# The residual stays in SBUF, and the last norm runs inside the feed-forward's last turn

## What was changed

The write stage writes its result into a tensor that lives on through the feed-forward, and still stores it to memory. The feed-forward turns the tiles straight from that tensor, with three buffers in PSUM in place of two. The first turn's sums are copied over the residual; the others are added. In the last turn the order of the products is changed, the sums are scaled by s_down in place (tiles 4 to 7 first without the last turn's products), and the residual is added from memory by accumulating DMAs that GpSimd issues. Statistics follow on VectorE, the root on GpSimd, the normalisation on ScalarE, and the stage of its own is gone. The first turn is peeled off the loop. The core of the diff:

```diff
-def cross_write(nc, mem, sem, C, X, scratch):
+def cross_write(nc, mem, sem, C, X, scratch, x2):
-        h = [sb(f"h_pair{p}", [P, 2, D], F32) for p in range(PAIRS)]
+        h = [x2[:, 2 * p:2 * p + 2, :] for p in range(PAIRS)]
...
-        G = [ps(f"G{t}", [P, SEQ], F32) for t in range(2)]
-        U = [ps(f"U{t}", [P, SEQ], F32) for t in range(2)]
+        GU = [ps(f"ffn_GU{t}", [P, 2 * SEQ], F32) for t in range(2)]
+        G, U = [t[:, 0:SEQ] for t in GU], [t[:, SEQ:2 * SEQ] for t in GU]
         Y = [ps(f"Y{r}", [P, D], F32) for r in range(2)]
+        XT = (Y[0], Y[1], GU[1])
...
+        LAST = TURNS - 1
+        LAST_ORDER = (0, 2, 1, 3)
+        SCALED = (0, 1, 2, 3, 4, 5, 6, 7)
+        s_down = raw[:, 0, 0, :].bitcast(F32)
+        scaled = {t: raw[:, s, m, :].bitcast(F32) for t, (s, m) in zip(range(NT // 2, NT), WEIGHTS[1:])}
+        s_down_loaded, x2_added = sem("s_down_loaded"), [sem(f"x2_added{t}") for t in range(NT)]
...
-                for s, m in WEIGHTS[:2]:
-                    load_w(0, s, m)
-                for t in range(IN, NT):
-                    sp.wait_ge(x2_turned, t - IN + 1)
-                    sp.dma_start(x2_t[t % IN], scratch["x2"][t]).then_inc(x2_loaded[t % IN], 16)
-                for s, m in WEIGHTS[2:]:
+                for s, m in WEIGHTS:
                     load_w(0, s, m)
                 for s in range(2):
                     load_s(0, s)
...
 
+                sp.wait_ge(w_lo, 6 * LAST + 1)
+                sp.dma_start(s_down, X["s_down"]).then_inc(s_down_loaded, 16)
+                for t in range(NT):
+                    sp.wait_ge(o_ready, t + 1)
+                    sp.dma_start(out[t], acc[:, t, :]).then_inc(stored, 16)
+                sp.wait_ge(stored, 16 * NT)
+
...
-                pool.memset(acc[:, :, :], 0.0).then_inc(acc_zero, 1)
+                order = Chain(pool, pool_order, 1 + 3 * NT)
+                order(pool.memset(minus[:, :], -1.0))
+
+                def add_x2(t, n):
+                    pool.wait_ge(acc_scaled, n)
+                    pool.dma_start(acc[:, t, :], scratch["x2"][t], accum_op=ALU.add).then_inc(x2_added[t], 16)
+
+                def scale_and_shift(t):
+                    pool.wait_ge(stats_ready, t + 1)
+                    order(pool.tensor_tensor(shift[:, t:t + 1], mv[:, t, 0:1], minus[:, :], ALU.mult))
+                    order(pool.tensor_tensor(rstd[:, t:t + 1], mv[:, t, 1:2], C.eps[:, 0:1], ALU.add))
+                    order(pool.tensor_tensor(rstd[:, t:t + 1], rstd[:, t:t + 1], C.half[:, 0:1], ALU.pow))
+                    pool.tensor_tensor(shift[:, t:t + 1], shift[:, t:t + 1], rstd[:, t:t + 1], ALU.mult
+                                       ).then_inc(rstd_ready, 1)
+
+                for n, t in enumerate(SCALED):
+                    add_x2(t, n + 1)
+                for t in range(NT):
+                    scale_and_shift(t)
+                order.full()
 
...
-                def turn(i, last):
+                def turn_x2(t):
+                    if t >= 3:
+                        pe.wait_ge(x2_lo, t - 2)
+                    for c in range(KC):
+                        last = pe.transpose(XT[t % 3][:, c * P:(c + 1) * P], acc[:, t, c * P:(c + 1) * P], C.ident[:, :])
+                    last.then_inc(x2_turned, 1)
+
+                def turn(i):
                     for s in range(2):
                         present = whether_lower(i, s)
                         pe.wait_ge(w_lo, 6 * i + 2 * s + 2)
                         if s == 0:
                             pe.wait_ge(total_read, 3 * i + 1)
+                        if isinstance(i, int) and s == 0:
+                            pe.wait_ge(x2_lo, NT // 2)
                         chosen(present, lambda lower: gate_up_half(i, s, 0, lower))
+                        if isinstance(i, int) and s == 0:
+                            pe.wait_ge(x2_lo, NT)
                         if s == 0:
                             pe.wait_ge(added, NT * i + 1)
                         total_of(i, s + 1)
...
+                def last_turn(i):
+                    present = [None] * 3
+                    for s in range(2):
+                        present[s] = whether_lower(i, s)
+                        pe.wait_ge(w_lo, 6 * i + 2 * s + 2)
+                        if s == 0:
+                            pe.wait_ge(total_read, 3 * i + 1)
+                        else:
+                            pe.wait_ge(h_ready, 4 * i + 1)
+                        chosen(present[s], lambda lower: gate_up(i, s, 0, lower))
+                        if s == 0:
+                            pe.wait_ge(added, NT * i + 1)
+                        total_of(i, s + 1)
+                    present[0] = whether_lower(i, 0)
+                    chosen(present[0], lambda lower: gate_up(i, 0, 1, lower))
+                    present[2] = whether_lower(i, 2)
+                    pe.wait_ge(total_read, 3 * (i + 1))
+                    pe.wait_ge(h_lo, 4 * i + 2)
+                    chosen(present[2], lambda lower: [down(i, t, lower, False) for t in range(4)])
+                    present[1] = whether_lower(i, 1)
+                    pe.wait_ge(h_ready, 4 * i + 3)
+                    chosen(present[1], lambda lower: gate_up(i, 1, 1, lower))
+                    present[2] = whether_lower(i, 2)
+                    pe.wait_ge(h_lo, 4 * i + 4)
+                    chosen(present[2], lambda lower: [down(i, t, lower, False) for t in range(4, NT)])
+
                 for t in range(NT):
-                    pe.wait_ge(x2_loaded[t % IN], 16 * (t // IN + 1))
-                    if t >= 2:
-                        pe.wait_ge(x2_lo, t - 1)
-                    for c in range(KC):
-                        last = pe.transpose(Y[t % 2][:, c * P:(c + 1) * P], x2_t[t % IN][:, c * P:(c + 1) * P],
-                                            C.ident[:, :])
-                    last.then_inc(x2_turned, 1)
-                pe.wait_ge(ones_made, 1)
-                total_of(0, 0)
-                pe.wait_ge(x2_lo, NT)
-                with pe.Fori(0, TURNS - 1) as i:
-                    turn(i, False)
-                turn(TURNS - 1, True)
+                    turn_x2(t)
+                    if t == 4:
+                        pe.wait_ge(ones_made, 1)
+                        total_of(0, 0)
+                turn(0)
+                with pe.Fori(1, LAST) as i:
+                    turn(i)
+                last_turn(LAST)
 
...
+                def normalise(t):
+                    act.wait_ge(rstd_ready, t + 1)
+                    act.activation(acc[:, t, :], acc[:, t, :], ACT.Identity, scale=rstd[:, t:t + 1],
+                                   bias=shift[:, t:t + 1]).then_inc(o_ready, 1)
 
...
                 def add(i, t):
                     dve.wait_ge(down_done, NT * i + t + 1)
-                    dve.tensor_tensor(acc[:, t, :], acc[:, t, :], Y[t % 2][:, :], ALU.add).then_inc(added, 1)
-
-                def turn(i, last):
+                    if isinstance(i, int):
+                        dve.tensor_copy(acc[:, t, :], Y[t % 2][:, :]).then_inc(added, 1)
+                    else:
+                        dve.tensor_tensor(acc[:, t, :], acc[:, t, :], Y[t % 2][:, :], ALU.add).then_inc(added, 1)
+
...
+                chain = Chain(dve, dve_order, NT + NT // 2)
+
+                def scale(t):
+
+                    dve.wait_ge(s_down_loaded, 16)
+                    dve.tensor_tensor(acc[:, t, :], acc[:, t, :], s_down, ALU.mult).then_inc(acc_scaled, 1)
+
+                def finish_sum(t):
+                    dve.wait_ge(down_done, NT * LAST + t + 1)
+                    dve.tensor_tensor(acc[:, t, :], acc[:, t, :], Y[t % 2][:, :], ALU.add).then_inc(added, 1)
+                    dve.wait_ge(added, NT * LAST + t + 2)
+                    scale(t)
+
+                def finish_scaled(t):
+                    dve.wait_ge(down_done, NT * LAST + t + 1)
+                    dve.tensor_tensor(scaled[t], Y[t % 2][:, :], s_down, ALU.mult).then_inc(added, 1)
+                    dve.wait_ge(added, NT * LAST + t + 2)
+                    dve.wait_ge(x2_added[t], 16)
+                    chain(dve.tensor_tensor(acc[:, t, :], acc[:, t, :], scaled[t], ALU.add))
+
+                def statistics(t):
+                    dve.wait_ge(x2_added[t], 16)
+                    dve.bn_stats(stats[:, t, 0, :], acc[:, t, 0:SEQ])
+                    chain(dve.bn_stats(stats[:, t, 1, :], acc[:, t, SEQ:D]))
+                    stand(dve, dve_waits_met)
+                    dve.bn_aggr(mv[:, t, :], stats[:, t, :, :]).then_inc(stats_ready, 1)
+
+                def last_turn(i):
+                    for n in (2, 3):
+                        split(i, n)
+                    for pos, n in enumerate(LAST_ORDER[:2]):
+                        gated(i, pos, n)
+                        read_total(i, 1 + pos)
+                        gated_lower(i, pos, n)
+                        if pos == 0:
+                            for k in (4, 5):
```

(113 more changed lines are left out.)

56 lines of the change are left out of this document (7 added, 49 removed).

## The computation

```python
# x2 is the normalised output of the cross block, (1024 rows, 1024)
g = (x2 @ w_gate.T) * s_gate            # weights are int32 in -127..127, 2752 wide
u = (x2 @ w_up.T) * s_up
y = ((silu(g) * u) @ w_down.T) * s_down
out = layernorm(x2 + y)                 # (r - mean) / sqrt(var + 1e-5), no gain
```

## The kernel as it stood

| | us |
|---|---|
| time, median of three runs (lowest to highest) | 1839.03 (1837.67 to 1840.03) |
| the profiled execution's own time | 1835.37 |
| its span | 1833.6 |
| TensorE busy over the span | 1535.2 (84%) |
| VectorE busy over the span | 1047.1 (57%) |
| TensorE busy between 1734 and 1782 | 45.62 of 48.00 |
| TensorE busy between 1790 and 1834 | 0.00 of 44.00 |

### One profiled run, no edit

The page is one execution under the profiler, slowest core; times in us unless marked ns, Lnnn a source line. Parts: engine busy times, 40 slices in busy tenths (PEclk is TensorE's granted clock), DMA queues, the critical chain, the costliest instruction groups (busy, mean ns, idle before and its releaser), DMA issues. The chain is left out here.

```text
span 1833.6 us, 26063 instructions
## 1 busy us (share of the span) xinstructions
PE 1535.2 (84%) x8898; PEld 1158.6 (63%) x8898; DVE 1047.1 (57%) x2288; ACT 632.3 (34%) x1520; POOL 458.2 (25%) x559
## 2 busy tenths in 40 slices
PE   5899989999984899639896797844999999999980
PEld 4677767777762677525553565633777777777760
DVE  2354544555464366426664857564666666666647
ACT  3344444444352111125553655533222222222210
POOL 1343443445342244215551001101000000000007
PEclk9999999999985899756766888976999999999995
DMA  4101101110003755241206211006122222222014
GB/s 161 35 1 58 59 15 47 59 59 1 24 24 106 220 154 166 86 126 43 74 13 244 54 24 46 23 23 230 58 69 69 69 69 70 69 71 70 30 34 162
DMA packets 75480, 138.19 MB, mean 75 GB/s; under 512 B 8790, under 2 KB 47720, under 8 KB 74600
## 3 DMA queue, kind: packets, MB, share of 16 engines
q1 hardware_dynamic: 74792, 132.55, 21.6%
q0 software_dynamic: 576, 4.19, 1.1%
HBM read 98.97 MB, written 33.55 MB: 72 GB/s over the span
## 5 line engine op out<-in xcount | busy, mean ns | idle before, releaser
L314 POOL TENSOR_TENSOR sa_probs<-sa_probs,sa_inverse 128x128 f32<-128x128 f32 (+3 forms) x256 | 178.9, 723 | 278.3 <-DVE sa_inverse L284 278.3
L249 ACT ACTIVATE sa_probs<-sa_S,sa_shift 128x128 f32<-128x128 f32 (+3 forms) x256 | 132.7, 523 | 195.7 <-DVE sa_shift L277 190.8
L475 PE MATMUL sa_projected<-xh,wh 128*128 128x512 f32 x384 | 162.7, 424 | 35.3 <-DVE xl L583 12.1
L236 DVE COPY sa_probs_t<-sa_T 128x128 f32<-128x128 f32 (+2 forms) x192 | 88.3, 486 | 181.9 <-PE sa_T L196 181.7
L1970 POOL TENSOR_TENSOR ffn_sum<-ffn_acc,s_down 128x1024 f32<-128x1024 f32 x8 | 21.4, 2706 | 530.7 <-DMA s_down<-in_s_down 529.3
L475 PE MATMUL sa_projected<-xh,wl 128*128 128x512 f32 x384 | 153.1, 399 | 0.0
L475 PE MATMUL sa_projected<-xl,wh 128*128 128x512 f32 x384 | 152.8, 398 | 0.0
L1821 ACT ACTIVATE ffn_gate<-G,ffn_scales 128x512 f32<-128x512 f32 x44 | 30.3, 689 | 340.3 <-PE U L1739 340.3
L277 DVE CUSTOM_DVE_ANT_0 sa_S<-sa_S,causal 128x128 f32<-128x128 f32 (+3 forms) x256 | 121.0, 514 | 45.6 <-PE sa_S L179 40.6
L1755 PE MATMUL Y<-ffn_hi,ffn_hh 128*128 128x512 f32 x352 | 141.5, 402 | 3.8 <-DVE ffn_acc L1885 3.8
L1739 PE MATMUL G<-x2h,ffn_hi 128*128 128x512 f32 x352 | 141.7, 403 | 3.0 <-DVE ffn_lo L1849 3.0
(11 more groups left out here) (236 smaller groups left out, 3317.3 us busy)
## 6 DMA issues: line engine op xcount, KB each, us to landing
ffn_raw<-in_ffn SPq DMA_DIRECT2D x66, 512.0 KB, 3.6
wraw<-in_wqkv SPq DMA_DIRECT2D x24, 512.5 KB, 4.7
scratch_o_hi<-oh SPq DMA_DIRECT2D x8, 512.0 KB, 2.6
scratch_o_lo<-ol SPq DMA_DIRECT2D x8, 512.0 KB, 3.0
woraw<-in_wo SPq DMA_DIRECT2D x8, 512.0 KB, 5.3
oh_t<-scratch_o_hi SPq DMA_DIRECT2D x8, 512.0 KB, 4.6
ol_t<-scratch_o_lo SPq DMA_DIRECT2D x8, 512.0 KB, 5.9
x_t<-in_x SPq DMA_DIRECT2D x8, 512.0 KB, 6.3
```

Source lines behind the costliest of these rows:

```text
L236: eng_copy(A.probs_t[:, u % RING, j, 0:n, :], A.T[:, j % 2, 0:n, :]).then_inc(A.lifted_s if lifted_by_scalar(j) else A.lifted_v, 1)
L249: act.activation(A.probs[:, s % RING, j, 0:n], A.S[:, j, 0:n], ACT.Exp, bias=A.shift[:, s % RING, j:j + 1], scale=-1.0, accum_out=A.sums[: ...
L314: last = pool.tensor_tensor(p, p, A.inverse[:, u % RING, j:j + 1].broadcast_to((P, n)), ALU.mult)
L475: last = pe.matmul(bank[:, :], w[:, m, c, :], x[:, c, at], start=(k == 0), stop=(k == len(terms) - 1), skip_group_check=True)
```

## Measured

Faster: a run takes 1.6% less time than it did.

| | before | after |
|---|---|---|
| median, us | 1838.35 | 1808.53 |
| lowest to highest, four runs each | 1836.21 to 1840.03 | 1806.94 to 1812.36 |
| ratio, 95% interval | | 0.9835 (0.9817 to 0.9853) |
| span of the profiled execution | 1833.6 | 1805.2 |

What follows compares the result with a forecast made beforehand. TensorE was taken to bound the unchanged middle turns and VectorE the last turn; about 7 us saved at the start and 20 at the end make 27 to 28, so 1811 us, between 1803 and 1820.

Steps and rivals of the forecast that it cites:

- the forecast's 27 to 28: Whole kernel: about 7 us saved at the feed-forward's start and 20 us at its end make 27 to 28 us.
- The first flag 14.2 us into the stage, the first product 17.7 us, about 7 us saved: Start of feed-forward: residual not reloaded, transposes from about 1250.4, flag near 1264.5, first product near 1268, about 7 us saved.
- What the start saves ends there: Turns between the two ends: bound by TensorE and unchanged, so the start saves only about 7 us.
- From the first down product VectorE's chain sets the end, 43 us: Last turn: from about 1762 VectorE's sums, scales, last gating and statistics, with about 4 us idle, take 43 us.
- the idle time: Last turn: about 4 us in which VectorE stands idle, counted within its 43 us.
- The new order moves the down products ahead by 7 us and pays 4: Last turn: first down product passes the last gate-and-up product (7.3 us), pays about 4 us flag wait: 1762, not 1765.
- 2, 1.3 and 5.2 us from the last statistics to the end: Kernel's end: rstd on GpSimd 2 us, ScalarE 1.3, and 5.2 from last result to end, as before; ends near 1813.5.
- Slower only if the peeled turns or the accumulating transfers stalled the engines: Slower case: peeled turns and accumulating transfers stall engines by more than the 27 to 28 us saved; chance 0.03 slower.
- the forecast's example: Slower case at the end: 4 us at each of eight accumulations in a row, giving 1844 us.

## Looking back

### Why the prediction held, and where its steps missed

The forecast was 1811 us, between 1803 and 1820; the kernel takes 1808.5 us, and before 1838.35. Both ends of the feed-forward save, as forecast, and the turns between do not change. In stretches counted inside the profiled executions 31.6 us are saved, 4 more than the forecast's 27 to 28. That the times themselves miss it by only 2.5 us is in part luck, as the stages ahead of the feed-forward, which the change leaves alone, differ by some us from one execution to the next.

**The main cause** is that the norm's separate stage at the end is gone. From the last turn's first gating on VectorE to the end of the kernel it takes 68.9 us in place of 90.8, which is 21.9 us of the 31.6. With the start of the feed-forward put back and only the end changed, the kernel took 0.9894 of the time before (0.9862 to 0.9927). Most of it comes from dropping the stage itself. With the norm inside the feed-forward's stage but wholly behind the last sums, that stretch took 75.1 us: 15.7 us are saved with no overlap at all. What goes is seen in the trace before: 5.3 us between the last sum and the stage's first product on GpSimd, the wait for that product, adds of over 3.3 us in each pass, and 5.2 us between the two passes in which VectorE stands still. No run separates these from each other. The GpSimd products of the first pass and the first add of the second, from the kernel before:

```profile
1786.52 11.20 POOL L1970 TENSOR_TENSOR ffn_sum<-ffn_acc,s_down 128x1024 f32<-128x1024 f32 x4 [529.27 <-DMA s_down<-in_s_down]
```

```profile
1811.49 3.36 DVE L1986 TENSOR_TENSOR ffn_sum<-ffn_sum,x_tile 128x1024 f32<-128x1024 f32 x1 [5.20 <-POOL ffn_sum L1970]
```

The rest comes from laying the norm's work and its transfers over the last products. With the last turn's products in the order of the other turns that is worth 7.8 us (75.1 to 67.3); the new order of the products gives 1.6 us of it back.

**The second cause** is the start of the feed-forward. With only the start changed, and the last turn and the separate norm as before, the kernel took 0.9928 of the time before (0.9905 to 0.9952), and from the stage's beginning to its first turn's last sum 63.9 us in place of 73.7. The turns between lost nothing of it: the time from there to the last turn was 418.84 us in the kernel before, and between 418.66 and 418.84 in the changed kernel and in all that were run with parts of the change.

Point by point:

- *The first flag 14.2 us into the stage, the first product 17.7 us, about 7 us saved.* Measured 14.0, 17.8, and 7.3 us saved.
- *What the start saves ends there.* Missed: the first turn gained another 2.3 us, 9.6 in all. The products that came first ran at half speed before and not after. Before, TensorE had idled for 3 us, and the first thirteen matmuls of 512 columns stood 0.43 us apart (granted clock 0.50 between 1275.34 and 1280.5, the 1.2 GHz level). After, transposes ran right up to the products, and the clock rose while they ran: 0.50 between 1269 and 1270.5, 1.00 between 1270.7 and 1271.2. The products stood 0.23 us apart from the second on, at 1.00, the 2.4 GHz level. The forecast had no term for the granted clock. The windows of the kernel before (the eight us from the first product) and of the changed one (the transposes, then the same eight us), with the busy time of PE, PEld, DVE, ACT and POOL, then the granted clock, the share of DMA and GB/s:

```profile
1275.28:1283.28 8.00, 7.94 (x23) 6.32 (x24) 3.36 (x3) 0.00 (x0) 0.00 (x0) 0.63 0.49 135
```

```profile
1265.48:1271.27 5.79, 4.60 (x26) 4.60 (x27) 3.89 (x6) 1.78 (x2) 0.00 (x0) 0.55 0.34 95
1271.27:1279.27 8.00, 7.78 (x38) 6.09 (x36) 7.06 (x6) 3.60 (x5) 0.00 (x0) 1.00 0.30 78
```

  The same eight us hold 23 matmuls before and 38 after.
- *From the first down product VectorE's chain sets the end, 43 us.* Measured 43.6 us, from 1755.1 to 1798.75. The sum was right, though two of its parts made up for each other: the operations took 37.8 us in place of 39, and the idle time, which the forecast put at about 4 us without a row, was 5.8 (3.1 ahead of the first sum, 2.7 around the last gating). The picture was also incomplete, as the accumulating transfers form a second chain. In the changed kernel each tile landed at least 6.2 us before VectorE took it. But in the kernel with the order of the products put back, four scales moved ahead of the last gating left the end where it was (67.7 us against 67.3 without the move), as VectorE then waited 4.4 us for transfers; with the transfers left out as well it fell to 62.8 us.
- *The new order moves the down products ahead by 7 us and pays 4.* The wait for the flag was 3.2 us, and the slow matmuls behind it cost another 1.5, so 4.7, and the first down product came 2.6 us sooner. As a gain it was misjudged: with the order of the other turns put back, and nothing else, the stretch from the last turn's first gating to the end took 67.3 us in place of 68.9. The earlier down products only let VectorE begin earlier on a chain in which the last gating, and the waits around it, then stand too, and these took 4.1 us.
- *2, 1.3 and 5.2 us from the last statistics to the end.* Measured 1.4, 1.2 and 3.7: at the end of the old norm four tiles were stored close together, and the last store landed 4.2 us after its issue; now one is stored, and lands after 2.6. The three together come to about the 2 us by which the end came out better than forecast (21.9 in place of 20).
- *Slower only if the peeled turns or the accumulating transfers stalled the engines.* No stall of the peeled turns is seen. The transfers stalled nothing in the changed kernel; they came in about 2.5 us apart, where the forecast's example had 4 us each.

Why the adds of the old norm were long can be read from two traces. In the kernel before, an add of 1024 columns that came while GpSimd had a product running took 1.7 to 3.4 us, and 1.22 us where GpSimd had none. With the old norm behind the new start, one add began 0.06 us ahead of a product: it took 1.23 us, the product was held up instead (3.36 us in place of 2.34), and the end came 1.8 us sooner than in the kernel before. The Trainium skill, "SBUF — State Buffer", section "SBUF: two separate sides", says that VectorE and GpSimd take a shared pair of ports as an exclusive lock, where whichever comes first holds it for a whole instruction, and names a VectorE operation with two SBUF inputs beside a GpSimd operation that reads SBUF as such a case. Both traces agree, and in the changed kernel, where GpSimd does no large products, scales with two SBUF inputs take 1.22 us each.

One thing was not tried: adding the residual on VectorE from a copy in SBUF in place of the transfers. Whether its adds (1.22 us each) would fit better is open.

### What to carry to other kernels

A tail stage behind a barrier can be worth dissolving even before anything of it is laid over earlier work: here 15.7 of 21.9 us came without overlap. Before reordering products to start a tail sooner, add up the chain of the engine that ends last; here the new order cost 1.6 us. And when work is taken off that engine, look for the transfers behind it, and for the order in which they queue: moving 4.6 us of scales, and with them four transfers ahead of those that were wanted first, gave nothing until the transfers were gone too.

### What the hardware showed that was not expected

Accumulating transfers into SBUF ran in series at about 205 GB/s (windows of four us of the changed kernel show 195 to 212): eight tiles of 512 KB, 4.19 MB, need about 20.5 us at that, and tiles landed about 2.5 us apart, while issuing one took GpSimd only 0.9 us. The plain stores of the same 512 KB that were queued behind the last of them landed 1.2 to 1.3 us apart. In the kernel with nothing of the norm over the products, where stores of results ran beside them, the last accumulating transfers came 3.8 us apart. The Trainium skill, "DMA: Bandwidth & Descriptors", section "Issuing engines are not separate DMA queues", says that transfers of all issuing engines run on the same 16 DMA engines and interleave; the spacing of 3.8 us beside stores that another engine issued agrees.

The stages that the change does not touch differed between profiled executions by up to 12.8 us, mostly beginning behind 500 us, with a different granted clock for the same work. Between 510 and 600 us, for the kernel before and for the one with nothing of the norm over the products (columns as in the windows above):

```profile
510.00:600.00 90.00, 56.25 (x471) 37.48 (x469) 47.73 (x165) 35.23 (x108) 30.72 (x42) 0.70 0.24 79
```

```profile
510.00:600.00 90.00, 64.28 (x486) 44.05 (x484) 45.16 (x168) 31.69 (x104) 32.33 (x44) 0.59 0.16 55
```

About as many matmuls kept TensorE busy for 56.3 us at a granted clock of 0.70 and for 64.3 us at 0.59. The stretch from the first turn's last sum to the last turn's first gating agreed to 0.2 us in the same executions. What sets the clock in the earlier stages was not looked into.
